# Moving TensorE's wait for the ones of the two row buffers to the last group of period 4

**Trace summary.** The page is one execution under the profiler, slowest core; times in us unless marked ns, Lnnn a source line. Parts: engine busy times, 40 slices in busy tenths (PEclk is TensorE's granted clock), DMA queues, the critical chain, the costliest instruction groups (busy, mean ns, idle before and its releaser), DMA issues.

```text
span 1111.4 us, 21040 instructions
## 1 busy us (share of the span) xinstructions
PE 809.8 (73%) x4997; PEld 630.5 (57%) x4997; DVE 653.9 (59%) x1791; ACT 263.9 (24%) x534; POOL 798.1 (72%) x844
## 2 busy tenths in 40 slices
PE   2058877778777777877877777776677788778796
PEld 1026655556556565655655665565565566556575
DVE  7867755555654655655555555555554456555576
ACT  5853211111111111211111111111111112111126
POOL 6757777777777777777777777777777777777710
PEclk9989989898998988998898898999998889988898
DMA  9966544545555555555454455545555454445415
GB/s 314 355 193 178 168 126 133 153 134 145 147 146 148 144 145 146 146 146 146 118 151 132 143 146 144 147 147 147 144 145 146 145 144 138 126 139 148 139 42 231
DMA packets 106698, 171.59 MB, mean 154 GB/s; under 512 B 17997, under 2 KB 76089, under 8 KB 106585
## 3 DMA queue, kind: packets, MB, share of 16 engines
q0 software_dynamic: 39408, 107.66, 33.6%
q1 hardware_dynamic: 66089, 62.76, 18.1%
q10 hardware_dynamic: 1088, 0.00, 0.1%
HBM read 156.72 MB, written 13.64 MB: 153 GB/s over the span
## 4 chain that ended last, share of the span: by engine, by line
POOL 44%; issue 26%; PE 12%; DMA 10%; ACT 3%; DVE 3%; DVEq 0%; POOLq 0%; ACTq 0%; SPq 0%
POOL ring L612 41%; DMA ring<-h_rows,idx 10%; PE bank L704 5%; PE bank L728 3%; PE bank L721 2%; ACT y_t L916 2%; POOL raw L548 1%; PE bank L714 1%; POOL ring L548 1%; POOL acc L548 1%; PE bank L715 1%; ACT acc L898 1%; DVE acc L1115 1%; DVE early_stats L972 0%; DVE acc L1131 0%
## 5 line engine op out<-in xcount | busy, mean ns | idle before, releaser
L612 POOL DMA_INDIRECT ring<-h_rows,idx x765 | 739.1, 966 | 238.5 <-issue 224.9
L704 PE MATMUL bank<-ring,sel 128*64 128x257 f32 x1556 | 236.9, 424 | 242.5 <-DMA ring<-h_rows,idx 213.3
L1115 DVE TENSOR_TENSOR acc<-acc,bank 128x189 f32 x416 | 145.8, 350 | 301.1 <-PE bank L715 168.6
L704 PEld LDWEIGHTS bank<-ring,sel 128*64 128x64 f32 x1556 | 108.8, 144 | 315.7 <-issue 174.7
L879 ACT ACTIVATE grp<-bank 128x257 f32<-128x257 f32 x208 | 80.3, 386 | 763.7 <-PE bank L715 750.6
L728 PE MATMUL bank<-acc,w 128*128 128x182 f32 (+2 forms) x840 | 159.7, 338 | 0.2 <-ACT acc L906 0.2
L721 PE MATMUL bank<-acc,w 128*128 128x182 f32 (+2 forms) x840 | 157.1, 342 | 0.0
L721 PEld LDWEIGHTS bank<-acc,w 128*128 128x128 f32 x840 | 147.0, 214 | 0.0
L728 PEld LDWEIGHTS bank<-acc,w 128*128 128x128 f32 x840 | 142.4, 208 | 0.5 <-ACT acc L906 0.4
L714 PE MATMUL bank<-ident,grp 128*128 128x128 f32 x416 | 101.9, 331 | 17.5 <-DVE acc L1115 17.5
L714 PEld LDWEIGHTS bank<-ident,grp 128*128 128x128 f32 x416 | 45.5, 153 | 111.7 <-issue 100.3
(11 more groups left out here) (107 smaller groups left out, 579.3 us busy)
## 6 DMA issues: line engine op xcount, KB each, us to landing
acc<-first_sums SPq DMA_DIRECT2D x34, 819.0 KB, 6.6
ring<-h_rows,idx POOLq DMA_INDIRECT x765
raw<-h_rows SPq DMA_DIRECT2D x640, 1.0 KB
thr<-h_rows SPq DMA_DIRECT2D x640, 1.0 KB
xh<-in_x SPq DMA_DIRECT2D x12, 512.0 KB, 10.8
h_rows<-y_t SPq DMA_DIRECT2D x12, 512.0 KB
h_rows_sb<-h_rows SPq DMA_DIRECT2D x33, 182.0 KB
out<-xh SPq DMA_DIRECT2D x11, 512.0 KB
```

The source lines that it names most:

```text
L612: pool.indirect_dma_start(out=to[:, 0:D], out_offset=None, in_=h_dram, in_offset=bass.IndirectOffsetOnAxis(ap=idx[:, b, q * TILES + t:q * ...
L704: last = pe.matmul(group_ps[q % 2][u * COLS:(u + 1) * COLS, :], sel[:, q % 2, t, :], rows, start=(v == 0), stop=(v == RUN_TILES - 1), tile ...
L1115: dve.tensor_tensor(to, to, turned[:, :, u, 0:SEL].rearrange("p h (v n) -> p v h n", v=SUMS), ALU.add).then_inc(added, 1)
```

**Old kernel.**

- time, median of three runs: 1114.06 us (1113.97 to 1115.65)
- profiled execution, its own time: 1113.25 us
- span of the profiled execution: 1111.4 us
- PE busy: 809.8 us (73%)
- GpSimd busy: 798.1 us (72%)
- VectorE busy: 653.9 us (59%)
- ScalarE busy: 263.9 us (24%)
- chain that ended last, by engine: POOL 44%, issue 26%, PE 12%, DMA 10%
- mean granted TensorE clock: 0.913 of full speed

**Task.**

```python
h = jnp.maximum(_layernorm(x, axis=-1), 0.0)
z2 = jnp.concatenate([h[src], h[dst]], axis=1)
e = z2 @ W1 + b1
deg = seg(jnp.ones((dst.shape[0],), h.dtype))           # seg: segment_sum over dst
mean_agg = seg(e) / jnp.maximum(deg, 1.0)[:, None]
dir_av = seg(e * jnp.abs(wn)[:, None])                  # wn: edge weight / its sum over dst
dir_dx = jnp.abs(seg(e * wn[:, None]) - h)
out = jnp.concatenate([h, mean_agg, dir_av, dir_dx], axis=1) @ W2 + b2
out = out * snorm_n
# batch norm over the nodes, relu, h + out
return x + out
```

**Modification.** TensorE's wait for both memsets of ones no longer stands ahead of the edge loop. It stands in `sum_group`, for one group only: `HAND_FIRST * GROUPS - 1` is group 29, the last of period 4. SyncE's wait at L500 and the memsets stay as they are.

```diff
@@ -686,6 +686,8 @@
                     pe.wait_ge(spare_gathered[g - spare_first], 16 * TILES)
                 else:
                     pe.wait_ge(gathered[q % RING], from_pool(i, r, q))
+                if known(g, HAND_FIRST * GROUPS - 1):
+                    pe.wait_ge(hand_ones, 2)
                 by_hand = has_hand(k, q, r)
                 if by_hand:
                     buf, use = hand_use(i, r)
@@ -794,7 +796,6 @@
                 product(p, j, b)
 
             pe.wait_ge(grp_consts, 2)
-            pe.wait_ge(hand_ones, 2)
             pe.wait_ge(ring_ones, 1)
             edge_loop(pe, group, product_and_last, ((0, 1), (2,), (3, 4), (5,)))
             product(GROUPS, periods, 0)
```

**Estimate beforehand.** The prediction took GpSimd's later gathers to pace the kernel, so that the earlier start at the head reaches the end. It took off 3.9 us for this and gave 1110.2 us, range 1108.9 to 1112.6.

**After the run.** About level: a run takes 0.46% less time than it did.

The changed kernel takes 1110.01 us, the median of six runs (1107.63 to 1112.34), against 1115.08 us of the kernel before in the same series (1113.97 to 1116.08). The ratio is 0.9954, with a 95% interval of 0.9938 to 0.9971: faster by 0.46%, between 3.2 and 6.9 us. The profiled execution took 1111.0 us, its span is 1109.2 us.

What follows compares the result with a forecast made beforehand.

Steps and rivals of the forecast that it cites:

- The wait at the head binds, the one at group 29 does not: TensorE's edge loop: group 0 can start near 58.26 us, 4.1 us earlier; group 29's wait costs only its own instruction.
- ScalarE's square root for the normalization of early group 5 moves to 62.6 us: Early groups on ScalarE: the root moves from 66.69 to 62.6 us, 4.1 us earlier or slightly less.
- GpSimd may start only 2.5 us earlier, and its slack ahead of group 6 absorbs the rest: GpSimd's first row gathers: if stored rows of h allow only 2.5 us, 2.96 us idle before 84.38 us absorbs the rest.
- a chain and not GpSimd: Behind the first product: group 0 releases ScalarE's copy, normalization of early group 4 and root of group 5, 4.1 us earlier.
- The later gathers pace the kernel and keep their length, so the shift reaches the end: Later edge loop: gathers, 765 of 966 ns, 224.9 us of issue between, keep number and length; head's shift reaches the end.
- The size: Whole kernel: 3.9 us taken off, giving 1110.2 us; chance 0.75 of faster by over 0.2%.
- The strongest way to slower: Later groups fall out of step with the ring: a sixth added to 13.6 us, head's gain lost, 1116.3 us; slower 0.04.

**Why the prediction was right, and where it was off.**

The forecast was 1110.2 us, 3.9 us below the 1114.06 us of the kernel before; measured were 1110.01 us, 5.07 us below the 1115.08 us of the kernel before in the same series. That the two times differ by only 0.2 us is in part luck: the gain was 1.2 us larger than forecast, and the base of the series 1.0 us higher.

The main cause: TensorE's first product had stood behind GpSimd's memsets of ones, which come only after forty early gathers, and the data that it needed had been ready for four microseconds. The change let it start at 58.61 instead of 62.37 us. With the old wait put back into the changed kernel the first product came at 62.61 us and the time was that of the kernel before again (ratio 0.9994, 0.9979 to 1.0009). With the kernel before otherwise untouched and the memsets moved two gathers ahead, the first product came at 59.75 us and the time fell by 2.42 us (ratio 0.9981, 0.9966 to 0.9995).

How the gain reaches the end is read from single executions, one trace each, in us. The 13th gather is the first of group 13, which may start only behind TensorE's group 6; the last is the 781st:

| kernel | first product | first gather of h | 13th gather | last gather | 13th to last |
|---|---|---|---|---|---|
| before | 62.37 | 66.72 | 84.38 | 1061.79 | 977.41 |
| changed | 58.61 | 64.25 | 80.41 | 1059.54 | 979.13 |
| changed, old wait put back | 62.61 | 67.13 | 85.10 | 1060.98 | 975.88 |
| before, ones 4 gathers earlier | 60.24 | 65.83 | 82.87 | 1060.71 | 977.84 |
| before, ones 2 gathers earlier | 59.75 | 64.27 | 81.60 | 1058.52 | 976.92 |
| changed, first gather of h held behind group 3 | 58.33 | 68.40 | 83.50 | 1064.39 | 980.89 |
| changed, no wait at group 29 | 58.56 | 64.36 | 80.37 | 1061.74 | 981.37 |
| changed, ones 4 gathers earlier | 58.38 | 63.89 | 80.47 | 1059.65 | 979.18 |

From the 13th gather on, GpSimd issues one after another for 976 to 981 us, whatever the head did: 0.97 us each on average and 0.30 us between. In the traces of the kernel before and the changed kernel only one later gather waited longer than 0.4 us, by 1.5 us, in both. So the head's shift is handed on, and each execution adds up to 3 us of its own up or down. Over the eight traces GpSimd's idle time in this stretch is 234.2 to 235.5 us and its busy time 741.6 to 746.7 us: what the executions differ by there is mostly the length of the gathers. The column of the last gather can't be set against the medians of the runs: the traced executions with the old wait put back (1111.09 us) and with the ones two gathers earlier (1110.11 us) were the fastest of their twelve, those with the first gather held (1115.74 us) and without the wait at group 29 (1111.78 us) the slowest of theirs.

Point by point:

- The wait at the head binds, the one at group 29 does not: right. The first group's selection was ready at 58.35 us, and the product began 0.26 us behind it. The prediction had the product at 58.26 us. Without the wait at group 29 the kernel took 1109.27 us, and nothing more can be seen to be gained there.
- ScalarE's square root for the normalization of early group 5 moves to 62.6 us: nearly. It came at 62.94 us, 3.75 us earlier than before and not 4.1. ScalarE's normalization of group 4 ahead of it ran from 60.97 to near 63.0 us, and the root followed it; the prediction gave the variances as the bound, which were ready at 62.44 us.
- GpSimd may start only 2.5 us earlier, and its slack ahead of group 6 absorbs the rest: right, almost to the digit. Its first gather of rows of h moved by 2.47 us, and the idle time ahead of the 13th shrank from 2.96 to 1.46 us, while the gather itself moved by 3.97 us. What held the first gather at 64.25 us is the stored rows of h, as the prediction allowed for. SyncE waits for the same stores, and its next transfer (63.46 us) went out 0.79 us ahead of that gather. The distance is the same 0.79 us with the ones four gathers earlier in the changed kernel (63.10 and 63.89 us) and with them four gathers earlier in the kernel before, where the stores came late (65.04 and 65.83 us). The slack was no luxury: with GpSimd's first gather held until 68.40 us, the 13th came at 83.50 us and the time was 1114.12 us, although TensorE was as early as in the changed kernel. The prediction called what follows the first product "a chain and not GpSimd". That holds up to the 13th gather, and only because the twelve gathers ahead of it still fit, with 1.16 us left beyond the usual 0.30 us.
- The later gathers pace the kernel and keep their length, so the shift reaches the end: right, to within what single executions add (966 ns a gather before, 968 ns after; from the 13th to the last GpSimd's busy time grew by 1.7 us, from 742.1 to 743.8 us).
- The size: 3.9 us were forecast, and the medians differ by 5.07 us, with an interval of 3.2 to 6.9 us that holds both that and the 3.97 us at the 13th gather. No cause for a gain above the head's is shown.
- The strongest way to slower (later groups fall out of step with the gathers) was priced from the 13.6 us that GpSimd waited for TensorE before its gathers into the ring. By the rows these are 27 waits, and 25 of them are the 0.30 us that stand ahead of any gather; only the waits of 4.45 and 1.53 us were more, 5.4 us in all beyond 0.30 us each. The first of them is the head itself, and the second stands in the changed kernel as before, at 1.52 us: in that trace no group fell out of step, and the price was too high.

What stays open: with the ones set four gathers earlier, the kernel before gained only 2.48 us, and the changed kernel, with the same edit, took 1111.19 us against 1109.27 us of the changed kernel without the wait at group 29, measured in the same series. The one trace of the former shows a prologue that ran 1.6 us late. The one trace of the latter, of an execution faster than its median, shows nothing late. So whether memsets moved ahead of the last four early gathers cost 2 us of their own is not shown either way.

**What to carry to other kernels.**

An initialization that is first used many stages later should be waited for where it is used: a semaphore wait at the head of a loop takes its time from all that the other engine does before the signal, here forty gathers, and not from the memset. To price it, find what would hold the engine next (here the selection, 4 us earlier), then the first point where the engine that sets the pace stands waiting for this chain, and count its slack there. In this kernel a shift at the start of the unbroken sequence of gathers reached the end, to within the noise. A gain of that size is seen only in medians of several runs, since two executions drifted apart by up to 5.5 us within the sequence (975.9 against 981.4 us).

**What the runs showed of the hardware.**

GpSimd's indirect gathers are not equally long: in the kernel before, 78 of the 781 gathers of rows of h (L612) show more than 1.00 us where the median is 0.946 us, in the changed kernel with the first of them held behind TensorE's group 3, 100 of 781. In the trace of the kernel before, of 124 gathers that overlap VectorE's product of two SBUF operands at L1127, 42 are among the long ones; of 293 that overlap the sum with a PSUM operand at L1115, 8. This is a coincidence in time and no run took those operations away.

In the traced execution of the kernel before with the ones four gathers earlier, a VectorE scalar operation on 128x832 elements took 2.08 us instead of the 0.59 to 0.78 us of the other seven traces, and ended at 27.34 us, 0.46 us behind GpSimd's copy beside it (25.89 to 26.88 us); VectorE was 0.3 us later than in the changed kernel ahead of it, 1.8 us behind it, and still 1.6 us at the first selection. The Trainium skill's page "SBUF — State Buffer", in its section "Who interferes with whom", says that VectorE in a two-port mode and GpSimd exclude each other for a whole instruction, and names `tensor_scalar` as one that can enter such a mode. The trace fits that in part: the row ends behind the copy's end. But it starts 0.63 us ahead of the copy and is 1.3 to 1.5 us longer than elsewhere, more than the copy's whole 0.99 us, so this one row does not show that the copy alone held VectorE. That this overlap is what makes executions differ was not tested.
